# Attention on eight cores: the running sums over keys move from GpSimd to VectorE

## The diff under test

The function `add_keys` goes from GpSimd's program to VectorE's. There the addition of tile n stands right behind `prob_low(n)`, under the same waits on the exponential. GpSimd's program in the units holds only the additions of the bias row to x, one behind the other, each unit's as soon as its x is loaded.

```diff
@@ block.gpsimd @@
-            def add_keys(u, m):
-
-                if m > 1:
-                    pool.wait_ge(s_key_sum, sums(u) + m - 1)
-                elif u > 0:
-                    pool.wait_ge(s_sum_turn, (u - 1) * SUM_TURNS + 1)
-                n = tiles(u) + m
-                pool.wait_ge(s_prob, n + 1)
-                before = prob[(n - 1) % DEPTH] if m == 1 else key_sum
-                nc.gpsimd.tensor_tensor(key_sum[:, :], before[:, :], prob[n % DEPTH][:, :],
-                                        ALU.add).then_inc(s_key_sum, 1)
...
             for u in range(NU):
-                for m in range(1, NT):
-                    add_keys(u, m)
-                    if m % 3 == 2 and m // 3 < TPU:
-                        add_bias(u, m // 3)
+                for j in range(TPU):
+                    add_bias(u, j)
@@ block.vector @@
+            def add_keys(n):
+
+                u, m = n // NT, n % NT
+                if m == 0:
+                    return
+                if m > 1:
+                    dve.wait_ge(s_key_sum, sums(u) + m - 1)
+                elif u > 0:
+                    dve.wait_ge(s_sum_turn, (u - 1) * SUM_TURNS + 1)
+                dve.wait_ge(s_prob, n + 1)
+                before = prob[(n - 1) % DEPTH] if m == 1 else key_sum
+                nc.vector.tensor_tensor(key_sum[:, :], before[:, :], prob[n % DEPTH][:, :],
+                                        ALU.add).then_inc(s_key_sum, 1)
...
                     prob_low(1)
+                    add_keys(1)
...
                         prob_low(n + DEPTH - 1)
+                        add_keys(n + DEPTH - 1)
```

## The program it belongs to

```python
q = (x @ wq + bq).reshape(b, n, 64)       # n = 2048 tokens, width 512
k = (x @ wk + bk).reshape(b, n, 64)
v = (x @ wv + bv).reshape(b, n, 512)
energy = jnp.einsum('bnr,bmr->bnm', q, k)
attn = jax.nn.softmax(energy, axis=-1)
out = jnp.einsum('bnm,bmd->bnd', attn, v).reshape(b, c, h, w)
return out @ wo + bo + x
```

## Where the time went without the edit

| what | before |
|---|---|
| time, median of 3 runs (lowest to highest) | 317.82 us (317.77 to 318.28) |
| the profiled execution: span of its slowest core | 315.9 us |
| busy TensorE (matmuls) / VectorE / ScalarE / GpSimd | 292.2 / 266.5 / 142.4 / 132.8 us |
| chain that ended last: VectorE / TensorE / GpSimd | 37% / 25% / 5% |
| running sums on GpSimd (L356), mean of one | 1.27 to 1.81 us in the timeline |
| bias additions on GpSimd (L363), 16 in all | 27.8 us, mean 1.739 us |
| VectorE, slices 9 to 12 (71 to 103 us), tenths | 8 9 7 9 |
| GpSimd, the same slices | 0 0 1 8 |
| `bias_row` is written (L653) | in the first 80 us |
| matmuls in 135-150, 150-165, 165-180, 180-195 us | 63, 68, 64, 46 |
| matmuls in 195-210, 210-225 us | 67, 68 |
| TensorE busy in 285-300 us (last unit) | 15.00 us, 82 matmuls, some of half width |

### Profiler output for the unedited kernel

The page is one execution under the profiler, slowest core; times in us unless marked ns, Lnnn a source line. Parts: engine busy times, 40 slices in busy tenths (PEclk is TensorE's granted clock), DMA queues, the critical chain, the costliest instruction groups (busy, mean ns, idle before and its releaser), DMA issues.

```text
span 315.9 us, 3775 instructions; the slowest of 8 cores (312.0 to 315.9 us)
## 1 busy us (share of the span) xinstructions
PE 292.2 (93%) x1313; PEld 236.0 (75%) x1313; DVE 266.5 (84%) x339; ACT 142.4 (45%) x263; POOL 132.8 (42%) x90
## 2 busy tenths in 40 slices
PE   7949999999999799689999987999999699999994
PEld 6738878888777577568887765888777478888873
DVE  2578657768979999996999999699999969999964
ACT  3444656566266445234544553354454223542520
POOL 0064000000018546543565653436676342878840
PEclk9987999999999999999999997999999799999998
DMA  7802932130000000000420000033000000200005
GB/s 163 226 11 81 280 147 70 46 111 2 0 0 0 2 0 0 1 2 0 174 93 2 0 0 1 0 135 133 0 2 0 1 1 33 102 0 2 0 0 133
DMA packets 5154, 15.44 MB, mean 49 GB/s; under 512 B 784, under 2 KB 1808, under 8 KB 4240
## 3 DMA queue, kind: packets, MB, share of 16 engines
q1 hardware_dynamic: 5136, 15.21, 15.5%
HBM read 11.01 MB, written 4.19 MB: 48 GB/s over the span
## 4 chain that ended last, share of the span: by engine, by line
DVE 37%; PE 25%; issue 16%; DMA 8%; POOL 5%; ACT 5%; SPq 2%; POOLq 1%; DVEq 1%; ACTq 0%
DVE key_max L522 12%; DVE prob_lo L570 8%; DMA xt_in<-in_xT_dram 5%; PE o_ps L766 4%; DVE xt_lo L570 4%; PE o_ps L767 4%; DVE prob L562 4%; POOL key_sum L356 3%; PE o_ps L772 3%; DMA bkq<-in_bkq_dram 3%; DVE xt_lo L492 2%; PE o_ps L691 2%; PE o_ps L692 2%; PE o_ps L693 2%; DVE xt_in L562 2%
## 5 line engine op out<-in xcount | busy, mean ns | idle before, releaser
L356 POOL TENSOR_TENSOR key_sum<-key_sum,prob 128x512 f32<-128x512 f32 x37 | 59.6, 1612 | 52.2 <-ACT prob L423 52.0
L766 PE MATMUL o_ps<-v_hi,prob_hi 128*128 128x512 f32 (+1 forms) x172 | 68.2, 396 | 0.0
L767 PE MATMUL o_ps<-v_lo,prob_hi 128*128 128x512 f32 (+1 forms) x172 | 66.6, 390 | 0.0
L422 ACT ACTIVATE prob_hi<-prob 128x512 fp32r<-128x512 f32 x43 | 27.2, 633 | 75.3 <-DVE prob L562 54.8
L522 DVE TENSOR_TENSOR key_max<-ring,key_max 128x512 f32<-128x512 f32 x56 | 56.9, 1015 | 2.2
L570 DVE TENSOR_TENSOR prob_lo<-prob,prob_hi 128x512 fp32r<-128x512 f32 x43 | 43.7, 1015 | 5.4 <-ACT prob L423 5.3
L772 PE MATMUL o_ps<-v_hi,prob_lo 128*128 128x512 f32 (+1 forms) x172 | 46.4, 383 | 0.0
L562 DVE TENSOR_TENSOR prob<-ring,neg_row 128x512 f32<-128x512 f32 x43 | 44.2, 1028 | 0.3
L356 POOL TENSOR_TENSOR key_sum<-key_sum,xt_in 128x512 f32<-128x512 f32 x19 | 31.3, 1650 | 27.6 <-ACT xt_in L423 27.5
L766 PEld LDWEIGHTS o_ps<-v_hi,prob_hi 128*128 128x128 f32 x172 | 33.3, 194 | 7.8 <-issue 1.2
L767 PEld LDWEIGHTS o_ps<-v_lo,prob_hi 128*128 128x128 f32 x172 | 33.2, 193 | 6.4
(11 more groups left out here) (133 smaller groups left out, 501.5 us busy)
## 6 DMA issues: line engine op xcount, KB each, us to landing
xt_in<-in_xT_dram SPq DMA_DIRECT2D x8, 512.0 KB, 4.1
xnat<-in_x_dram SPq DMA_DIRECT2D x4, 1024.0 KB, 7.2
out_dram<-xnat SPq DMA_DIRECT2D x3, 1024.0 KB, 4.3
ring<-in_wo_dram SPq DMA_DIRECT2D x4, 256.0 KB, 6.2
ring<-in_wvT_dram SPq DMA_DIRECT2D x3, 256.0 KB, 6.1
out_dram<-xnat SPq DMA_DIRECT2D x3, 256.0 KB, 3.2
ring<-in_wvT_dram SPq DMA_DIRECT2D x2, 128.0 KB, 3.3
prob<-in_wkq_dram SPq DMA_DIRECT2D x1, 256.0 KB, 8.8
```

The costliest lines, as they stand in the source:

```text
L356: nc.gpsimd.tensor_tensor(key_sum[:, :], before[:, :], prob[n % DEPTH][:, :], ALU.add).then_inc(s_key_sum, 1)
L422: nc.scalar.activation(prob_hi[i][:, :], prob[i][:, :], ACT.Exp).then_inc(s_prob_hi, 1)
L766: nc.tensor.matmul(ps[:, cols], hi, v_hi[:, m, cols], start=m == 0, stop=False)
L767: nc.tensor.matmul(ps[:, cols], hi, v_lo[:, m, cols], start=False, stop=False)
```

## Measured

The kernel now needs 4.9% less time.

| what | before | after |
|---|---|---|
| time, median (lowest to highest) | 318.05 us (317.77 to 318.33) | 302.57 us (301.34 to 302.83) |
| ratio to before, 95% interval | | 0.9505 (0.9488 to 0.9522) |
| span of the profiled core | 315.9 us | 300.8 us |
| busy TensorE / VectorE / GpSimd | 292.2 / 266.5 / 132.8 us | 288.6 / 246.0 / 35.1 us |
| chain that ended last: TensorE / VectorE | 25% / 37% | 75% / 14% |

The kernel became 15.5 us faster. VectorE has 60 operations more and is busy 20.5 us less.

What follows compares the result with a forecast made beforehand. TensorE was taken to cap the gain at 7 us a unit. Gains of 13 to 14 us in three units and about 1 us in the last, less 3 us for early bias additions: 317.8 - 11.5, about 306.5 us, range 300 to 314.5.

Steps and rivals of the forecast that it cites:

- an addition on GpSimd costs VectorE more than VectorE's own addition: Where the two engines meet: one GpSimd addition costs VectorE up to 1.1 us, the same on VectorE about 0.6 us.
- TensorE caps the gain: In a unit's 60 us: TensorE's 241 matmuls need 53 us, so at most 7 us a unit can be gained.
- 0.3 to 0.5 us that the prediction gave each addition: VectorE time that each of a unit's 15 moved additions frees, 5 to 7 us a unit.
- 4.5 us for each of the three units with scores, 13 to 14 us: Gain counted for the three units with scores, below the 5 to 7 us a unit worked out before.
- The early bias additions: Units 0 and 1, near 80 us: eight GpSimd bias additions of 1.74 us beside VectorE's work, a loss of 3 us.
- The last unit: Final unit, bound by TensorE (15.00 of 15 us): gains only a wait at the end, about 1 us.
- The way to slower: Units: stretched records mostly free waiting, 60 additions cost VectorE 36 us, early bias additions delay unit 0; about 323 us, slower 0.13.

## Afterwards

### Why the prediction was right in direction and too small

The main cause: additions on GpSimd hold up VectorE's operations on two tiles in SBUF, and VectorE set the pace of the three units with scores. With 56 additions of the same shape on GpSimd that nobody waited for, and those sums left out on VectorE, the kernel took 316.97 us; with no such additions on either engine 296.75 us; with memsets on GpSimd at the same places 297.12 us. That is 20.2 us for 56 additions. The 14 of them in the last unit cost nothing (it takes 43.83 us with and without them), so each of the 42 others cost about 0.48 us, an estimate from these times.

The Trainium skill says, in "SBUF — State Buffer" under "Who interferes with whom", that a VectorE instruction with two SBUF inputs contends with a GpSimd instruction that reads SBUF and not with one that only writes it. The traces agree: 1.78 us behind an addition, 0.68 us beside a memset. The Trainium skill's "SBUF — State Buffer" also says, under "SBUF: two separate sides", that the one of the two that starts first has the shared ports for its whole instruction and the other is blocked. The trace of the kernel before agrees: a GpSimd addition runs from 182.50 to 184.07 us, and a VectorE operation that began at 182.84 us ends at 184.62, 0.55 us behind it.

By the runs the change sums up in this way. The sums no longer waited for, with 56 spare additions on GpSimd in their place: from 317.80 us before to 316.97, 0.8 us gained. The spare additions gone: to 296.75, 20.2 us gained. The 56 sums on VectorE, with the bias additions at their old places: to 300.84, 4.1 us lost. The bias additions bunched, as the change has them: to 302.57, 1.7 us lost. Together 15.2 us.

Point by point:

- That an addition on GpSimd costs VectorE more than VectorE's own addition: right. A VectorE operation behind one shows 1.1 us more; VectorE's own addition takes 0.60 us from start to start. In the kernel's time an addition on GpSimd cost 0.48 us by the estimate above, and one on VectorE about 0.10 us, 4.1 us over the same 42. The difference of 0.38 us lies in the 0.3 to 0.5 us that the prediction gave each addition, but not by its working: the 0.60 us on VectorE were for the most part not paid, as TensorE sets the pace of the units after the change.
- That TensorE caps the gain: right, but its size was off. The prediction took the four stretches of 15 us from 135 to 195 us for a unit, so 60 us, put 53 us as the least, and had 7 us as the most to be gained. From reciprocals to reciprocals units 1 and 2 took 57.84 and 58.05 us before, and 52.24 us with 56 of the sums on neither engine, so the most was 5.6 to 5.8 us there.
- The step that failed is the size of the term "4.5 us for each of the three units with scores, 13 to 14 us". On the profiled cores the three units gained 7.8, 5.4 and 5.7 us, 18.9 us together. Units 1 and 2 thus gained nearly all that TensorE leaves. The prediction's own working had 5 to 7 us a unit under a cap of 7, and it gave no reason for counting 4.5, which leaves part of the waiting in. None stayed: after the change TensorE does not wait for the block maxima in these units (2.5 us each before), nor does its granted clock fall behind that wait; in unit 1 it was 0.89 over the 15 us around the wait and is 1.00. Unit 0 gained more still, as its four bias additions went out of it: it took 59.6 us from the first row to its reciprocals before, 54.1 us with the sums on VectorE and the bias additions at their old places, and 51.8 us in the kernel after.
- The early bias additions, put at 3 us: the mechanism is there, with one part more. VectorE is late with the first block maxima, TensorE waits 3.07 us for them, and on the slowest core the granted clock is 0.86 in the 15 us around that wait and 0.91 in the next 15. The first row comes at 87.2 to 92.5 us on the eight cores, against 84.7 to 88.0 before, and 4.45 us later on the slowest core of each. The net cost was 1.7 us, since these additions cost something in the units too, 2.3 us in unit 0 alone. The prediction did not speak of the clock here, and the loss is found only on cores where it fell: on the two cores where it stayed at 1.00 the kernel after takes 294.8 and 296.1 us, less than the 297.7 to 299.5 us of the kernel with the bias additions at their old places.
- The last unit, put at about 1 us: 0.7 us measured (44.51 us before, 43.84 after). VectorE's wait of 1.19 us for GpSimd's last sum, at the end of that unit, is gone.
- The way to slower, that the stretched records are mostly waiting that costs nothing: refuted for the units with scores, which take 58 to 60 us with 56 additions on GpSimd that nobody waits for and 51.7 to 52.2 us without them. It is true for the last unit, which takes 43.83 us with these additions and 43.84 in the kernel after.
- By the profiled cores, then, 18.9 us were gained in the units and 0.7 in the last, and 4.45 lost before the first row, 15.1 us in all. The prediction had 13 to 14, 1 and 3. That its sum is only 4 us off is in part luck: the loss, too, was put too small, and this hid 1.5 us of what the units gained beyond the forecast.

### What to carry to other kernels

Giving an addition to an idle GpSimd did not relieve a busy VectorE here, as VectorE's operations read two operands from SBUF while GpSimd's addition read its own there: look whether VectorE's records of one shape have two lengths, and whether the long ones begin inside GpSimd's. A busy share does not show it: VectorE was 14.79 of 15 us busy with 14 operations before, and 14.69 of 15 us with 25 after. Compare what the operation costs VectorE there (here up to 1.1 us) with what it costs on VectorE itself (here 0.60 us). The memsets, which only write, could stay on GpSimd beside such operations, and what must read is best placed where VectorE is not the one that others wait for, as in the last unit here.

### What the runs showed of the hardware that was not expected

Not only operations with two inputs are held up. In the kernel before, the cast of 64x32, which takes 0.17 us elsewhere, took 1.26 to 1.28 us at the three rows of maxima where it began 0.04 to 0.05 us after a GpSimd addition; reductions and transposes kept their 0.7 us. The timeline of before at one of them:

```profile
190.03 1.27 POOL L356 TENSOR_TENSOR key_sum<-key_sum,prob 128x512 f32<-128x512 f32 x1 [2.54 <-ACT prob L423]
190.62 0.69 DVE L529 TENSOR_REDUCE block_top<-blocks 128x16 f32<-128x512 f32 x1
...
193.53 1.27 POOL L356 TENSOR_TENSOR key_sum<-key_sum,xt_in 128x512 f32<-128x512 f32 x1 [2.24 <-ACT xt_in L423]
193.58 1.26 DVE L539 CAST neg_parts<-neg_f 64x32 fp32r<-64x32 f32 x1
```

The Trainium skill's "SBUF — State Buffer" counts, under "Who interferes with whom", copies and casts among the operations that can run in a mode using two ports and then can contend; this one behaves so, at 1.26 us. In which mode it ran no trace shows, and on the profiled core of the kernel with memsets on GpSimd no such cast began beside one.

The low part of the values, with one input in PSUM and one in SBUF, was not held up: it kept 0.69 us in the kernel after at 81.10 us, inside the eight bias additions that GpSimd made from 76.26 us on (11.77 us of work), while the maxima around it, with two inputs in SBUF, stretched:

```profile
76.26 11.77 POOL L351 TENSOR_TENSOR xnat<-xnat,bias_row 128x512 f32<-128x512 f32 x8 [49.84 <-DVE bias_row L653]
...
78.63 2.43 DVE L508 TENSOR_TENSOR key_max<-ring,key_max 128x512 f32<-128x512 f32 x2
...
81.10 0.69 DVE L493 TENSOR_TENSOR v_lo<-o_ps,v_hi 128x512 fp32r<-128x512 f32 x1
...
81.70 2.76 DVE L508 TENSOR_TENSOR key_max<-ring,key_max 128x512 f32<-128x512 f32 x2
```
